# Second attention of a two-block gated cross-attention and MoE kernel: query jobs as one chain, weights' high halves on GpSimd, a semaphore for each head's minimum

**Trace summary.** One profiled execution on the slowest core, in us unless ns is written; L12 is line 12 of the kernel. 1 busy time (PEld: TensorE's weight loads), 2 busy tenths in 40 slices (PEclk: granted clock), 3 DMA queues, 4 the chain that ended last, 5 costly groups with the idle time before them and its releaser, 6 DMA issues.

```text
span 962.6 us, 18528 instructions
## 1 busy us (share of the span) xinstructions
PE 751.0 (78%) x5752; PEld 489.9 (51%) x5753; DVE 692.2 (72%) x1825; ACT 456.1 (47%) x1062; POOL 484.6 (50%) x578
## 2 busy tenths in 40 slices
PE   3379859679989696677778777749869999977994
PEld 1257645357765353344334333335647777754663
DVE  5878957757765777978888888838847878734467
ACT  3355335123332224889778888825124444422331
POOL 4384973676636557443434254110054445478883
PEclk8689977789999898777787778757979999978998
DMA  8034445534433213899789988921024444446444
GB/s 280 12 93 158 157 157 178 144 110 128 146 120 96 64 33 83 148 171 160 142 165 188 164 159 149 167 67 50 1 82 141 141 135 138 141 125 141 77 82 138
DMA packets 205588, 121.05 MB, mean 126 GB/s; under 512 B 146437, under 2 KB 197641, under 8 KB 205513
## 3 DMA queue, kind: packets, MB, share of 16 engines
q1 hardware_dynamic: 192648, 90.97, 39.0%
q0 software_dynamic: 12864, 29.14, 12.1%
HBM read 64.03 MB, written 32.98 MB: 101 GB/s over the span
## 4 chain that ended last, share of the span: by engine, by line
PE 34%; DVE 12%; ACT 9%; issue 6%; DVEq 3%; another core or an unknown queue 2%; DMA 2%; POOL 1%; POOLq 0%; ACTq 0%
PE PS L265 17%; PE PS L850 4%; DVE sb_wk L1448 4%; ACT sb_xnf L1411 4%; PE PS L789 3%; ACT sb_wkh L1411 3%; PE PS L1338 2%; PE PS L813 2%; PE PS L842 2%; PE PS L405 1%; DVE sb_x_sb L940 1%; DMA sb_wkh<-sb_wkh 1%; PE PS L272 1%; DMA sb_xnf<-sb_xnf 1%
## 5 line engine op out<-in xcount | busy, mean ns | idle before, releaser
L671 POOL DMA_INDIRECT sb_xnf<-token_table,sb_ids x120 | 115.8, 965 | 148.7 <-DVE sb_ids L585 63.1
L1448 DVE TENSOR_SCALAR_CACHE_REDUCE sb_wk<-PS 128x512 f16<-128x512 f32 x256 | 163.8, 686 | 26.7 <-PE PS L1338 20.6
L265 PE MATMUL PS<-sb_region,sb_wkh 128*128 x720 | 127.4, 330 | 2.9 <-issue 2.4
L265 PE MATMUL PS<-sb_xnT,sb_sgu 128*128 128x512 f16 x528 | 127.4, 394 | 1.1 <-DVE sb_lg L453 0.6
L1411 ACT ACTIVATE sb_wkh<-PS,sb_slotv 128x512 int16<-128x512 f32 x128 | 87.2, 708 | 21.6 <-DVE sb_wk L1448 19.8
L873 ACT ACTIVATE sb_wk<-PS 128x512 f32<-128x512 f32 (+1 forms) x48 | 28.6, 596 | 145.1 <-PE PS L265 114.4
L265 PEld LDWEIGHTS PS<-sb_region,sb_wkh 128*128 128x128 f16 x720 | 71.9, 102 | 45.4 <-issue 9.0
L1411 ACT ACTIVATE sb_xnf<-PS,sb_slotv 128x512 int16<-128x512 f32 x128 | 87.3, 702 | 14.8 <-DVE sb_wk L1448 14.1
L850 PE MATMUL PS<-sb_region,sb_wkh 128*128 x600 | 78.0, 277 | 9.9 <-DVE sb_wa L1029 8.8
L789 PE MATMUL PS<-sb_sdn,sb_wkh 128*128 128x256 f16 x544 | 70.8, 282 | 18.7 <-DVE sb_wkh L987 15.4
L265 PEld LDWEIGHTS PS<-sb_xnT,sb_sgu 128*128 128x128 f16 x528 | 52.6, 101 | 59.5 <-issue 8.8
(11 more groups left out here) (297 smaller groups left out, 1703.1 us busy)
## 6 DMA issues: line engine op xcount, KB each, us to landing
slot_table<-sb_wa SPq DMA_DIRECT2D x60, 256.0 KB
slot_table<-token_table SPq DMA_DIRECT2D x16, 640.0 KB
sb_stg<-gu SPq DMA_DIRECT2D x24, 352.0 KB, 4.4
sb_stg<-dn SPq DMA_DIRECT2D x24, 256.0 KB, 3.7
token_table<-sb_xnf SPq DMA_DIRECT2D x16, 256.0 KB, 4.1
sb_stg<-sgu SPq DMA_DIRECT2D x8, 352.0 KB, 5.3
sb_x_sb<-x SPq DMA_DIRECT2D x1, 2048.0 KB, 11.9
out<-sb_x_sb SPq DMA_DIRECT2D x16, 128.0 KB
```

The costliest lines, as they stand in the source:

```text
L265: last = nc.tensor.matmul(out_, lhs(i, c), rhs(j, c), start=(c == 0 and n == 0 and not begun), stop=(c == C - 1 and n == 2 and not more))
L671: nc.gpsimd.indirect_dma_start(xg[l][:, 2 * (g % XR) + n, :], None, xw[l][:, :], bass.IndirectOffsetOnAxis(ap=ids[:, 2 * g + n:2 * g + n + ...
L1448: last = nc.vector.tensor_scalar(h_any[(2 * s + h) % 6], PS[:, (2 * s + h) % LB, :], LEVELS, None, ALU.add, ALU.min, accum_out=h_nb[s % 3] ...
```

**Timings so far.**

| | before |
|---|---|
| median of 3 runs | 963.65 us (962.46 to 965.65) |
| the profiled execution | 964.37 us, span 962.6 us |
| TensorE matmuls busy | 751.0 us, 78% |
| VectorE busy | 692.2 us, 72% |
| ScalarE busy | 456.1 us, 47% |
| GpSimd busy | 484.6 us, 50% |
| row minima of the attention, L1448 | first at 374.4 us, last at 624.2 us |

**Reference program.**

```python
q = (x @ Wq + bq).reshape(1, B * N, H, hd)          # B*N = 2048, H = 16, hd = 16
kv = (cond @ Wkv + bkv).reshape(1, -1, 2, H, hd)    # 512 keys
...
q = _fq_sym(q, axis=-1)      # s = max|q| / 127 of each row and head; round(q / s) * s
k = _fq_sym(k, axis=-1)
v = _fq_sym(v, axis=2)
attn = jnp.einsum('bhqd,bhkd->bhqk', q, k)
attn = jax.nn.softmax(attn.astype(jnp.float32), axis=-1)
attn = _fq_unsigned(attn, axis=-1)                  # 255 levels below the row's largest
out = jnp.einsum('bhqk,bhkd->bhqd', attn, v)
...
x = x + jnp.tanh(g_xattn[1]) * (out @ Wp + bp)
```

**Change tried.** The splitting of the weights during the attention had its first part (`hi`) on ScalarE and the two others on GpSimd; now all three parts are on GpSimd, in three turns for each item. VectorE signals each head's minimum instead of each pair's, and ScalarE waits for each head's. The query jobs of group G hang on one start, `chain_start(G)`, and are spread over 16 steps (for the later groups they start four steps before the former group's tiles do); the fractions are cut in three jobs at steps 7, 8 and 10 of the chain. In the output's chain the high halves move from step 7 to 6, low halves from 9 to 7, the products from 9 and 10 to 8 and 9, the update from 12 to 10, and the statistics of two tiles from step 13 to steps 11 and 12.

```diff
@@ -1058,7 +1058,6 @@
             return combine
 
 
-        high_done = sem("high_done")
         p_v = sem("p_v"); p_vq = sem("p_vq"); p_vT = sem("p_vT"); p_sv = sem("p_sv"); p_wh = sem("p_wh")
         p_k = sem("p_k"); p_kq = sem("p_kq"); p_kT = sem("p_kT"); p_kd = sem("p_kd"); p_kpad = sem("p_kpad"); p_kf = sem("p_kf"); p_ks = sem("p_ks")
         q_xn = sem("q_xn"); q_xT = sem("q_xT"); q_xh = sem("q_xh"); q_xl = sem("q_xl"); q_ps = sem("q_ps")
@@ -1271,15 +1270,20 @@
             at_least(dve, q_ps, 0, G)
             nc.vector.tensor_tensor(q_hl[:, 1, :], q_bank, q_hl[:, 0, :], ALU.subtract).then_inc(q_xl, 1)
 
-        def query_fractions(dve, G):
-            q4 = q_bank.rearrange(heads2, h=HEADS, d=HD)
+        q4 = q_bank.rearrange(heads2, h=HEADS, d=HD)
+
+        def query_largest(dve, G):
             at_least(dve, q_ps, 0, G + 1)
             at_least(dve, q_int, 0, 2 * G)
             nc.vector.tensor_reduce(q_s, q4, AX, ALU.max, apply_absolute_value=True)
+
+        def query_scales(dve, G):
             dve.drain()
             nc.vector.tensor_scalar(q_s, q_s, 0.25 / SW / 127.0, 1e-8, ALU.mult, ALU.max)
             dve.drain()
             nc.vector.reciprocal(small[:, 0:2, :], q_s)
+
+        def query_fractions(dve, G):
             dve.drain()
             nc.vector.tensor_tensor(q_t.rearrange(heads2, h=HEADS, d=HD), q4, bc(small[:, 0:2, :], HD),
                                     ALU.mult).then_inc(q_frac, 1)
@@ -1310,17 +1314,19 @@
             if i == 9:
                 queries_low(dve, 0)
             if i == 11:
+                query_largest(dve, 0)
+                query_scales(dve, 0)
                 query_fractions(dve, 0)
 
-        def query_step(s, j):
-
-            g = s // GSTEPS
-            return g + 1 if s % GSTEPS == j + (2 if g == 0 else 0) and g + 1 < GROUPS else None
-
-        def rows_step(s):
-
-            G = 1 if s == 2 else s // GSTEPS + 2 if s % GSTEPS == GSTEPS - 1 else None
-            return G if G is not None and G < GROUPS else None
+        ROWS, TO_PE, HIGH_Q, LOW_Q, PRODUCTS, LARGEST, SCALES, FRACTIONS, PARTS, BACK, COPIES = 0, 1, 2, 3, 4, 7, 8, 10, 10, 12, 13
+
+        def chain_start(G):
+
+            return max((GSTEPS - 1) * (G - 1), GSTEPS * (G - 1) - 4)
+
+        def query_step(s, job):
+
+            return next((G for G in range(1, GROUPS) if chain_start(G) + job == s), None)
 
         def output_step(s, j):
 
@@ -1378,23 +1384,23 @@
                     logits(s + AHEAD)
                 if BEHIND <= s < NQ + BEHIND:
                     weighted(s - BEHIND)
-                if s == 1:
+                if s == 0:
                     query_transposes(pe, 1)
-                G = query_step(s, 1)
+                G = query_step(s, TO_PE)
                 if G is not None:
                     queries_pe(pe, G)
                 for j in range(2):
-                    G = query_step(s, 4 + j)
+                    G = query_step(s, PRODUCTS + j)
                     if G is not None:
                         query_products(pe, G, j)
-                    G = query_step(s, 10 + 2 * j)
+                    G = query_step(s, BACK + 2 * j)
                     if G is not None:
                         query_transposes(pe, 2 * G + j)
                 o = output_step(s, 6)
                 if o is not None:
                     output_transposes(o)
                 for j in range(2):
-                    o = output_step(s, 9 + j)
+                    o = output_step(s, 8 + j)
                     if o is not None:
                         project(o, j)
             meet(pe, 3)
@@ -1405,9 +1411,9 @@
                 wait_transposed(act, s - 4)
                 if s == 2:
                     at_least(act, c_used[0], 0, NT)
-                at_least(act, h_max, 0, s + 1)
                 for h in range(2):
                     head = 2 * pair + h
+                    at_least(act, h_max, 0, 2 * s + h + 1)
                     nc.scalar.activation(h_count[s % 4][:, h * CTX:(h + 1) * CTX], PS[:, (2 * s + h) % LB, :], ACT.Exp, scale=-1.0, bias=h_nb[u][:, h:h + 1],
                                          accum_out=o_sum[v][:, head:head + 1]).then_inc(h_exp, 1)
 
@@ -1418,24 +1424,20 @@
 
             at_least(act, s_hl[0], 0, NSH)
             at_least(act, s_d[0], 0, NSH)
-            split_high(act, BEFORE_KEYS)
             for s in range(STEPS):
                 t, pair = s // PAIRS, s % PAIRS
                 if s < NQ:
                     exponentials(s)
-                n, part = split_turn(s)
-                if part == 1 and n + 1 < len(items):
-                    split_high(act, n + 1)
-                if s == 2:
+                if s == 0:
                     query_copies(act, 1)
-                G = query_step(s, 2)
+                G = query_step(s, HIGH_Q)
                 if G is not None:
                     queries_act(act, G)
                 for j in range(2):
-                    G = query_step(s, 11 + 2 * j)
+                    G = query_step(s, COPIES + 2 * j)
                     if G is not None:
                         query_copies(act, 2 * G + j)
-                o = output_step(s, 7)
+                o = output_step(s, 6)
                 if o is not None:
                     output_high(o)
             meet(act, 3)
@@ -1445,9 +1447,8 @@
                 at_least(dve, h_exp, 0, 2 * (s - 3) + 2)
                 for h in range(2):
                     at_least(dve, h_qk, 0, 2 * s + h + 1)
-                    last = nc.vector.tensor_scalar(h_any[(2 * s + h) % 6], PS[:, (2 * s + h) % LB, :], LEVELS, None, ALU.add, ALU.min,
-                                                   accum_out=h_nb[s % 3][:, h:h + 1])
-                last.then_inc(h_max, 1)
+                    nc.vector.tensor_scalar(h_any[(2 * s + h) % 6], PS[:, (2 * s + h) % LB, :], LEVELS, None, ALU.add, ALU.min,
+                                            accum_out=h_nb[s % 3][:, h:h + 1]).then_inc(h_max, 1)
 
             def normalised(t):
                 at_least(dve, h_pv, 0, (t + 1) * PAIRS)
@@ -1483,21 +1484,28 @@
                     deviations_dve(dve, 4, EARLY, NT)
                 if pair == BEHIND + 1 and 1 <= t <= NT:
                     normalised(t - 1)
-                G = query_step(s, 4)
+                G = query_step(s, LOW_Q)
                 if G is not None:
                     queries_low(dve, G)
-                G = query_step(s, 8)
+                G = query_step(s, LARGEST)
+                if G is not None:
+                    query_largest(dve, G)
+                G = query_step(s, SCALES)
+                if G is not None:
+                    query_scales(dve, G)
+                G = query_step(s, FRACTIONS)
                 if G is not None:
                     query_fractions(dve, G)
-                o = output_step(s, 9)
+                o = output_step(s, 7)
                 if o is not None:
                     output_low(o)
-                o = output_step(s, 12)
+                o = output_step(s, 10)
                 if o is not None:
                     update(o)
-                o = output_step(s, 13)
-                if o is not None:
-                    stats(2 * o, 2 * o + 1)
+                for j in range(2):
+                    o = output_step(s, 11 + j)
+                    if o is not None:
+                        stats(2 * o + j)
             stats_end(0, NT)
             meet(dve, 3)
 
@@ -1558,35 +1566,13 @@
 
         def split_turn(s):
 
-            free = [r for r in range(NQ) if rows_step(r) is None and all(query_step(r, j) is None for j in (7, 8, 9, 10))]
+            free = [r for r in range(NQ) if all(query_step(r, j) is None for j in (ROWS, *range(PARTS, PARTS + 4)))]
             turns = 3 * (len(items) - BEFORE_KEYS)
             assert turns <= len(free)
             for p in range(turns):
                 if free[p * len(free) // turns] == s:
                     return BEFORE_KEYS + p // 3, p % 3
             return None, None
-
-        def split_high(act, n):
-            rows, src, hi, lo = items[n]
-            if n >= GU_EARLY:
-                act.wait_ge(experts_used, 1)
-            if n >= EXPERTS_END:
-                act.wait_ge(shared_used, 1)
-            wait_loaded(act, n)
-            nc.scalar.activation(hi, staged(n), ACT.Copy, scale=SW).then_inc(high_done, 1)
-
-        def split_scaled(pl, n):
-            pl.wait_ge(high_done, n - BEFORE_KEYS + 1)
-            nc.gpsimd.tensor_scalar(staged(n), staged(n), SW / 16, 16.0, ALU.mult, ALU.mult)
-
-        def split_low(pl, n):
-            rows, src, hi, lo = items[n]
-            pl.drain()
-            nc.gpsimd.tensor_tensor(lo, staged(n), hi, ALU.subtract).then_inc(stg_split[n % 4], 1)
-            if n == EXPERTS_END - 1:
-                pl.drain().then_inc(experts_ready[1], 1)
-            if n == len(items) - 1:
-                pl.drain().then_inc(shared_ready[1], 1)
 
         def split_items(pl, first, end):
```

(14 more changed lines are left out.)

**Effect.** About level: a run takes 0.48% more time than it did.

| | before | after |
|---|---|---|
| median of 42 runs each | 963.93 us (956.85 to 972.11) | 968.48 us (963.44 to 975.05) |
| after / before | | 1.0048, 95% interval 1.0034 to 1.0061 |
| profiled execution, span | 964.37 us, 962.6 us | 964.43 us, 962.7 us |
| first to last start of a row minimum | 374.4 to 624.2 us, 249.8 us | 372.0 to 625.1 us, 253.1 us |
| VectorE busy / ScalarE busy | 692.2 / 456.1 us | 689.6 / 443.6 us |

The changed kernel is slower by half a per cent, where 12 us less were forecast. The execution that was profiled is near the fast end of its 42 runs, so the two traces differ by only 0.1 us as a whole: the attention is 3.3 us longer in the changed kernel, but it starts 2.4 us earlier and what follows it is shorter by 0.8 us.

A forecast was written before the change was run, and what follows sets the result against it. The prediction took ScalarE as nearest its limit, no engine full, the rest stalls. It summed 9 (high halves) + 6 (shorter waits) - 3 (new TensorE places) = 12 us gain, to 952 us, between 944 and 964.

The forecast's parts named there:

- What bounds the kernel there: Second attention: no engine full, ScalarE nearest its limit (busy 25.81 of 30 us), the rest stalls when inserted jobs hold an engine.
- The high halves leave ScalarE: Second attention: about 16 us of weight-splitting work moves from ScalarE to GpSimd, of which about 9 us was counted as gain.
- The prediction's other side: Second attention: transposes and TensorE's bank ring set the pace, late queries cost 15 tiles 0.4 us each; 970 us; slower 0.07.
- The wait by head and the fractions in three jobs: Second attention: exponentials start one minimum (0.69 us) earlier and VectorE is held less, shortening waits; 6 us gain together.
- new places of jobs on TensorE: Second attention, TensorE: products now fall beside returning transposes, a cost of about 3 us.

**Why the prediction was wrong.**

The measured time lies outside the stated range of 944 to 964 us, on the side that had been given a chance of 0.07. The main cause of the measured outcome is the output's chain, which the change made tighter: the low halves on VectorE one step behind ScalarE's high halves instead of two, the update on VectorE one step behind TensorE's last projection instead of two, and ScalarE's high halves in the same step as TensorE's transposes instead of one behind. Put alone on the kernel before, it raised the time by a ratio of 1.0148 (about 14 us). With it taken back and all else as changed, the kernel measured 950.4 us, 0.9888 of the kernel before, which measured 960.4 us beside it; with it, 968.5 us, 1.0048 of the 963.9 us of the kernel before. So the change is a gain of about 11 us and a loss of about 15.

- What bounds the kernel there: the prediction said that no engine is full, that ScalarE is nearest to its limit, and that the rest is stalls behind inserted jobs. Stalls did decide: with ScalarE relieved of 16 us the attention took 253.1 us against 249.8, so the loss lies in idle time and not in work. But the reading of ScalarE came from a stretch of 30 us; over 376 to 624 us of the kernel before, VectorE was busy 209.2 us and ScalarE 208.0 us of 248, so neither stood nearer to its limit. And TensorE is full for some us at a time: in the 5 us before five of the seven updates of the changed kernel in that stretch it was busy for all 5.00 us, at a granted clock of 0.50 to 0.64.
- The high halves leave ScalarE, counted as 9 us of a possible 16: alone they gave 0.9925, about 7 us. The direction and, within the interval (0.9895 to 0.9954), the size were right. GpSimd took those of 512 and 704 columns at 620 and 777 ns each. The prediction's other side, in which GpSimd's longer turns make the queries late and the kernel ends at 970 us, came near the measured number but not by its way: VectorE waited for logits 2.1 us in all, fewer than before (20.6 us).
- The wait by head and the fractions in three jobs, counted together as 6 us: mis-sized, in two directions. The semaphore by head alone gave 0.9894, about 10 us, the largest gain of the four parts. The new query chain, with the fractions in three, gave 1.0008: nothing. What the fractions in three give without the chain's new steps was not tried. VectorE waited less for logits (20.6 to 14.6 us) but more at the query chain's own hand-overs, which also had become one step shorter (6.5 us at the queries' low halves, 5.1 us at their largest values).
- The step that failed: of everything that moves, the sum priced only "new places of jobs on TensorE", query products beside transposes, at about 3 us. The output's chain has no term in it: its cost was put at nothing, without a reason. The prediction looked at which jobs meet on TensorE and not at the distance from each job to the one that consumes it on another engine. The chain was not only moved but shortened, and that cost about 15 us. VectorE's wait in front of the update grew from 6.8 to 20.2 us, that in front of the output's low halves from none to 6.6 us. Each wait stops an engine that works in program order: in the one that was followed in time, the minima behind it could have run, since their logits lay ready, and ScalarE ran dry after them (2.73 us idle behind an update that had waited 2.76 us). The page "Perfetto Trace Analysis" of the Trainium skill, section "Tensor Engine Instruction (MATMUL, LD_WEIGHTS)", says that "ACT/DVE/GPSIMD are strict FIFO"; the trace agrees, since a minimum whose logits' matmul had ended at 455.50 us started at 458.66 us, behind the update.
- With only the update moved back by two steps (and the statistics behind it by one), its wait went to 0.0 us and the time to 963.6 us, 0.9983 of before, against 0.9888 with the whole chain moved back. So the update's distance is shown to cost about 6 of the 15 us. The rest hangs on the other steps of the chain: the low halves still waited 7.1 us and the high halves 6.8 us. How it divides between them, and how much is distance and how much the jobs' new neighbours, was not tried apart.
- The forecast, a gain of 12 us, is close to what the change gives without its output chain, 0.9888 or 11 us. That is partly luck: the 9 us for the high halves measured 7, the 6 us for signal and fractions measured 10 and nothing, and the parts do not add. The three other parts alone multiply to 0.9925 x 0.9894 x 1.0008 = 0.9827, and together they gave 0.9888. That they relieve partly the same waits would explain it; it is not shown.

**What to carry to other kernels.**

When engines run in program order and jobs are put at fixed steps of a loop, the step number is not a time: VectorE had finished the minima of its step 10 at 455.23 us, and TensorE its step 9 only at 457.95 us. Count, for each hand-over from one engine to another, how many steps lie between maker and user in the old and in the new order, and suspect each that shrinks to one or to none; look in the trace for the wait in front of the user, and remember that it stops everything behind it. A distance between maker and user is part of the schedule: taking steps out of the output's chain gained nothing and cost about 14 us alone.

**What the runs showed that had not been expected.**

A signal for each half of a pair instead of one for both was worth 1.06% of the whole kernel (954.6 against 964.8 us), against 0.75% for taking 16 us of work from ScalarE, one of the two busiest engines there (the two intervals, 0.9858 to 0.9930 and 0.9895 to 0.9954, overlap). In the trace it takes only 6.8 us from ScalarE's waits for the minima (33.9 to 27.1 us); the minima's first to last start fell by 4.4 us, from 249.8 to 245.4 us. The two profiled executions differ by 7.9 us in span: the other 3.5 us lie ahead of the first minimum and behind the last one, and the attention's 4.4 us are less than half of the 10 us between medians. Where the rest comes from stays open.

Giving GpSimd 16 us more of work in the attention, which reads and writes tiles in on-chip memory, left VectorE's minima at 684 ns against 686 ns (at 686 ns where only this part was changed). The page "GPSIMD Engine Reference" of the Trainium skill, section "Specifications", has the two share their interfaces to that memory, with contention only for VectorE instructions in a 2-port mode or with two inputs there; these minima read one input from PSUM, and the trace agrees that they are not slowed.

In the changed kernel the wait in front of the update was longer where TensorE's granted clock was lower. In one projection half at a clock of 0.50 (452.99 us) six products took 1.44 us; six products of the same shape took 0.81 us at 471.70 us of the same trace, where the clock was 1.00 (470 to 474 us). The wait was 0.41 us behind 5 us at a clock of 1.00, 2.56 us behind 0.76, and 2.76 to 4.08 us behind 0.50 to 0.64. The distance counts at an equal clock too: behind 5 us at 0.56 the wait was 1.51 us in the kernel before and 4.08 us in the changed one. The granted clock in the attention (376 to 624 us) was 0.71 in the changed kernel and 0.76 both before and with the output's chain put back:

```profile
376.00:624.00 248.00, 187.99 (x1633) 96.97 (x1631) 203.86 (x626) 195.45 (x529) 111.42 (x172) 0.71 0.86 158
```
```profile
376.00:624.00 248.00, 185.16 (x1695) 96.51 (x1692) 211.01 (x644) 199.87 (x543) 116.90 (x179) 0.76 0.91 164
```

The first row is the changed kernel's, the second that with the output's chain put back, in which TensorE, VectorE and ScalarE did more instructions in the same 248 us. A lower mean clock alone does not make the kernel slow: with the signal by head alone it was 0.73 in the same stretch, and that kernel gained 10 us on the kernel before. With the output's chain alone shortened it was 0.70, with the changed kernel's update moved back 0.72. How much of the 15 us goes through the clock, no run here tells apart.
